# The context attention loop and the plain attention loop of layer 1 joined in one block

**Profiler page.** One profiled execution on the slowest core, in us unless ns is written; L12 is line 12 of the kernel. 1 busy time (PEld: TensorE's weight loads), 2 busy tenths in 40 slices (PEclk: granted clock), 3 DMA queues, 4 the chain that ended last, 5 costly groups with the idle time before them and its releaser, 6 DMA issues. The chain is left out here.

```text
span 726.3 us, 18741 instructions
## 1 busy us (share of the span) xinstructions
PE 632.3 (87%) x6069; PEld 545.1 (75%) x6069; DVE 626.6 (86%) x1928; ACT 546.8 (75%) x1477; POOL 501.7 (69%) x605
## 2 busy tenths in 40 slices
PE   2545699999999999998667999999999999985896
PEld 1434589999999899997456888888888888874465
DVE  5988799989999999998588999999999999984587
ACT  6962599998998899888435877788888888873741
POOL 2655488778877888788345788887778778773351
PEclk9755999999999999999969999999999999997899
DMA  8501011111111111111021000000000000000001
GB/s 316 165 0 37 16 30 32 31 33 36 31 32 34 35 31 32 31 37 32 8 2 23 9 9 9 9 9 9 9 8 9 9 9 9 9 10 29 1 16 44
DMA packets 36479, 22.54 MB, mean 31 GB/s; under 512 B 10912, under 2 KB 34592, under 8 KB 36128
## 3 DMA queue, kind: packets, MB, share of 16 engines
q1 hardware_dynamic: 36384, 21.35, 10.3%
HBM read 20.29 MB, written 1.05 MB: 29 GB/s over the span
## 5 line engine op out<-in xcount | busy, mean ns | idle before, releaser
L1673 DVE SCALAR_TENSOR_TENSOR rope_b<-ps,w_xkv,const 64x256 f32<-64x256 f32 x256 | 123.7, 483 | 8.2
L1770 POOL TENSOR_TENSOR qkT<-rope_a,qkT 128x512 f16<-128x512 f32 x64 | 74.2, 1159 | 53.8 <-ACT qkT L1591 49.1
L1482 PE MATMUL ps<-hT,w_fqkv 128*128 128x256 f16 x768 | 96.9, 277 | 1.7 <-DVE hT L246 1.5
L1763 POOL TENSOR_TENSOR rope_a<-rope_a,rope_b 128x512 f32<-128x512 f32 x64 | 81.4, 1272 | 9.5 <-DVE rope_b L1673 9.5
L1482 PEld LDWEIGHTS ps<-hT,w_fqkv 128*128 128x128 f16 x768 | 76.3, 100 | 11.4 <-DVE hT L246 1.9
L1208 DVE CUSTOM_DVE_ANT_0 prob<-ps,mask,small 128x192 f32<-128x192 f32 (+1 forms) x128 | 56.7, 480 | 16.0 <-issue 14.4
L945 PE MATMUL ps<-probT,vpair 128*128 128x128 f16 (+1 forms) x768 | 63.5, 232 | 4.4 <-DVE oT L1227 4.4
L1061 ACT ACTIVATE prob<-prob,neg_max 128x192 f32<-128x192 f32 (+1 forms) x128 | 64.0, 501 | 3.3 <-DVE neg_max L1208 3.3
L1338 POOL TENSOR_TENSOR rope_b<-rope_b,qk_raw 128x512 f32<-128x512 f32 x32 | 40.7, 1271 | 35.2 <-DVE qk_raw L1183 35.2
L945 PEld LDWEIGHTS ps<-probT,vpair 128*128 128x128 f16 x768 | 55.9, 98 | 8.9 <-issue 5.7
L1669 DVE SCALAR_TENSOR_TENSOR rope_a<-ps,w_xkv,const 128x256 f32<-128x256 f32 x128 | 61.3, 479 | 1.3 <-PE ps L1482 0.8
(11 more groups left out here) (230 smaller groups left out, 1818.0 us busy)
## 6 DMA issues: line engine op xcount, KB each, us to landing
w_fo<-in_L_xattn_wq SPq DMA_DIRECT2D x2, 1024.0 KB, 9.2
w_fo<-in_L_xattn_wo SPq DMA_DIRECT2D x2, 1024.0 KB, 5.5
piece<-in_L_ffn_wq SPq DMA_DIRECT2D x16, 128.0 KB, 2.1
piece<-in_L_ffn_wk SPq DMA_DIRECT2D x16, 128.0 KB, 2.2
piece<-in_L_ffn_wv SPq DMA_DIRECT2D x16, 128.0 KB, 2.2
piece<-in_L_ffn_wo SPq DMA_DIRECT2D x16, 128.0 KB, 2.0
piece<-in_L_ffn_we SPq DMA_DIRECT2D x32, 64.0 KB, 1.9
x<-in_x SPq DMA_DIRECT2D x2, 512.0 KB, 5.7
```

Source lines behind the costliest of these rows:

```text
L1482: last = nc.tensor.matmul(bank(j % 2, 256 * i, 256 * i + 256), m.w_fqkv[:, w, c, i, bass.ds(h * HD, HD)], hT[:, a, c, bass.ds(b * S, S)], ...
L1673: nc.vector.scalar_tensor_tensor(out=rope_b[to, j % 2, cols], in0=bank(j % 2)[of, cols], scalar=bias[of, i, h:h + 1], in1=sinT[of], op0=AL ...
L1763: nc.gpsimd.tensor_tensor(rope_a[:, j % 2], rope_a[:, j % 2], rope_b[:, j % 2], ALU.add).then_inc(s["rope"], 1)
L1770: nc.gpsimd.tensor_tensor(m.qkT[:, j % 2, 1], rope_a[:, j % 2], m.qkT[:, j % 2, 0], ALU.subtract).then_inc(s["qlo"], 1)
```

**Old kernel.**

| what | value |
|---|---|
| time, median of 3 runs | 728.6 us (727.91 to 728.91) |
| the profiled execution, its own time | 728.1 us |
| its span | 726.3 us |
| TensorE matmul busy | 632.3 us (87%) |
| VectorE busy | 626.6 us (86%) |
| ScalarE busy | 546.8 us (75%) |
| GpSimd busy | 501.7 us (69%) |
| mean granted TensorE clock | 0.946 |

**Task.**

```python
def reference(x, ctx_2048, ...):
    ...                                  # layer 0
    x = x + _L1_xattn_ref(_layernorm(x), ctx_2048, ...)        # 16 query heads, 4 kv heads, 64 context keys + 256 own
    x = x + _L1_ffn_ref(_layernorm(x), ...)
    return x

def _L1_ffn_ref(hidden_states, ...):     # hidden_states: (4, 256, 256); 16 heads of 128
    a = _attention(_layernorm(hidden_states, ln1_w, ln1_b), wq, bq, wk, bk, wv, bv, wo, bo)   # rotary, causal
    h = hidden_states + a
    m = _moe(_layernorm(h, ln2_w, ln2_b), w_gate, we1, be1, we2, be2)
    return h + m
```

**Change tried.** One block does both attentions. The second loop's functions carry the prefix f_ and are otherwise those of before, with other buffers and banks: the transposed probabilities in bank 3 in place of 5, the output projection in bank 5 in place of 6, the V projection in bank 6 in place of 2. Batch 0's statistics, rows, transposes and first projections (heads 0 and 1) are issued among the last seven groups of the context loop; heads 2 and 3 follow around its last output projections. The transposes and halves of batches 1, 2 and 3 are issued in the plain loop's groups 0, 2 and 5. The subtraction for the low halves of the normalised rows moves from VectorE to GpSimd. The feature vectors, the mask and the bias are loaded or built during the context loop. The core of the diff:

```diff
+            def f_turn(b):
+                pe.wait_ge(f["rows"], 2 * b + 2)
+                done(pe, f["hi"], 4 * b - 4 if b > 1 else 0)
+                for c in range(C):
+                    for t in range(2):
+                        at = 256 * c + P * t
+                        last = nc.tensor.transpose(ln_bank[b][:, at:at + P], ln_rows[b][:, t, c * P:(c + 1) * P],
+                                                   m.ident)
+                last.then_inc(f["turned"], 1)
...
+            def f_project(n, j):
+                b, h, k = n // G, heads(n) + j, 4 * n + j
+                if b == 0:
+                    pe.wait_ge(s["wlo"], 4 * h + 4)
+                if n % G == 0 and j == 0:
+                    pe.wait_ge(f["lo"], b + 1)
+                done(pe, f["ra"], 2 * k - 2)
...
+            def f_out_project(n, j):
+                h, k = heads(n) + j, 4 * n + j
+                pe.wait_ge(f["olo"], k + 1)
+                pe.wait_ge(f["ohi"], k + 1)
+                if k == 0:
...
+            def f_slots(n, first, last):
+                for j in range(4):
+                    f_prob_turn(n, j)
+                    if not (last and j == 3):
+                        f_score(n + (j + 1) // 4, (j + 1) % 4)
+                    if not (first and j == 0):
+                        f_out_project(n - (j == 0), (j - 1) % 4)
+                    f_attend(n, j)
+                    for b in range(1, B):
+                        if n == early_turn[b] and j == 1:
+                            f_turn(b)
+                    if not last:
+                        f_project(n + 1, j)
+                        f_v_project(n + 1, j // 2, j % 2)
...
+                    if n == N - 2 and j == 2:
+                        pe.wait_ge(s["vlo"], 3 * N)
+                        f_turn(0)
+                    if n == N - 1 and j == 0:
+                        pe.wait_ge(s["khi"], N)
+                        pe.wait_ge(s["klo"], N)
+                        f_project(0, 0)
+                    if n == N - 1 and j == 1:
+                        pe.wait_ge(s["qhi"], 2 * N)
+                        pe.wait_ge(s["qlo"], 2 * N)
+                        f_project(0, 1)
+                    if n == N - 1 and j == 2:
+                        pe.wait_ge(f["hi"], 4)
+                        f_v_project(0, 0, 0)
+                        f_v_project(0, 0, 1)
...
+            pe.wait_ge(s["ra"], 2 * N)
+            pe.wait_ge(s["rb"], 2 * N)
+            f_score(0, 0)
             attend(N - 1, 3)
+            f_project(0, 2)
             out_project(N - 1, 2)
+            f_v_project(0, 1, 0)
+            f_v_project(0, 1, 1)
             out_project(N - 1, 3)
-
+            f_project(0, 3)
+            pe.wait_ge(s["phi"], 4 * N)
+            pe.wait_ge(s["plo"], 4 * N)
+            pe.wait_ge(s["ohi"], 4 * N)
+            pe.wait_ge(s["olo"], 4 * N)
+            f_slots(0, True, False)
+            for n in range(1, N - 1):
+                f_slots(n, False, False)
+            f_slots(N - 1, False, True)
+            f_out_project(N - 1, 3)
...
+            def f_hi(b, c):
+                act.wait_ge(f["turned"], b + 1)
+                done(act, f["lo"], b)
+                src, cols = ln_bank[b][:, 256 * c:256 * c + 256], slice(256 * b, 256 * b + 256)
+                nc.scalar.activation(hT[:, 0, c, cols], src, ACT.Identity, scale=ln_gain[:, c:c + 1],
+                                     bias=ln_shift[:, c:c + 1]).then_inc(f["hi"], 1)
+                nc.scalar.activation(ln_full[:, c], src, ACT.Identity, scale=ln_gain[:, c:c + 1],
+                                     bias=ln_shift[:, c:c + 1]).then_inc(f["hi"], 1)
...
+                    if n == N - 2 and j == 3:
+                        act.wait_ge(s_vec, 48)
+                        f_hi(0, 0)
+                        f_hi(0, 1)
+                    if n == N - 1 and j == 2:
+                        f_qk_hi(0, 0)
+                    if n == N - 1 and j == 3:
+                        f_v_copy(0, 0)
...
+            f_exponent(0, 0)
+            f_qk_hi(0, 1)
             out_hi(N - 1, 3)
-
+            f_prob_norm(0, 0)
...
+            def f_stats(b, t):
+                nc.vector.bn_stats(m.stats[:, 2 * b + t, :], x[:, 2 * b + t, :]).then_inc(f["stats"], 1)
+            def f_var(b):
+                dve.wait_ge(f["stats"], max(4, 2 * b + 2))
+                for T in (2 * b, 2 * b + 1):
+                    nc.vector.bn_aggr(m.meanvar[:, T, :], m.stats[:, T, :]).then_inc(f["var"], 1)
+                dve.wait_ge(f["var"], 2 * b + 2)
+                var = m.meanvar[:, 2 * b:2 * b + 2, 1]
+                nc.vector.tensor_scalar(roots[:, b, 0], var, 1e-5, None, ALU.add).then_inc(f["eps"], 1)
+                nc.vector.tensor_scalar(roots[:, b, 1], var, 1.0 + 1e-5, 1e-10, ALU.mult, ALU.add).then_inc(f["eps"], 1)
+            def f_rows(b, t):
+                T = 2 * b + t
+                dve.wait_ge(f["root"], b + 1)
+                done(dve, f["turned"], rows_free[b])
+                nc.vector.tensor_scalar(ln_rows[b][:, t], x[:, T, :], m.meanvar[:, T, 0:1], roots[:, b, 1, t:t + 1],
+                                        ALU.subtract, ALU.mult).then_inc(f["rows"], 1)
...
+                    if n == 1 and j % 2:
+                        f_stats(3, j // 2)
+                    if n == 3 and j == 1:
+                        f_var(3)
+                    if n == 4 and j % 2:
+                        f_rows(3, j // 2)
+                    if n in (2, 6, 7) and j % 2:
+                        f_inner({2: 1, 6: 2, 7: 3}[n], j // 2)
...
+            def early_rows(n, j):
+                if n in (N - 7, N - 6) and j % 2:
+                    f_stats(j // 2, n - (N - 7))
+                if n == N - 5 and j % 2:
+                    f_var(j // 2)
+                if n in (N - 4, N - 3) and j == 1:
+                    f_rows(0, n - (N - 4))
+                if n in (N - 4, N - 3) and j == 3:
+                    f_stats(2, n - (N - 4))
+                if n == N - 2 and j == 3:
+                    f_var(2)
+                    f_rows(1, 0)
+                    f_rows(1, 1)
+                if n == N - 1 and j == 0:
+                    f_inner(0, 0)
+                    f_inner(0, 1)
+                    dve.wait_ge(s_bias, 32)
+                    nc.vector.tensor_scalar(f_bias, f_bias, WS, None, ALU.mult).then_inc(s_wsbias, 1)
+                    dve.wait_ge(s_wsbias, 1)
+                if n == N - 1 and j == 1:
+                    dve.wait_ge(s["qT"], 2 * N)
+                    f_rope(0, 0, 0)
+                    f_rope(0, 0, 1)
+                if n == N - 1 and j == 2:
+                    f_rope(0, 1, 0)
+                    f_rope(0, 1, 1)
...
+            f_row_max(0, 0)
+            f_rope(0, 2, 0)
             out_lo(N - 1, 3)
-
+            f_row_inv(0, 0)
+            f_rope(0, 2, 1)
...
+            def f_root(b):
+                pool.wait_ge(f["eps"], 2 * b + 2)
+                nc.gpsimd.tensor_tensor(roots[:, b], roots[:, b],
+                                        m.neg_half[:, 0:4].rearrange("p (k t) -> p k t", k=2), ALU.pow).then_inc(f["root"], 1)
+            def f_lo(b):
+                pool.wait_ge(f["hi"], 4 * b + 4)
+                cols = slice(256 * b, 256 * b + 256)
+                nc.gpsimd.tensor_tensor(hT[:, 1, :, cols], ln_full, hT[:, 0, :, cols], ALU.subtract).then_inc(f["lo"], 1)
...
+                    for b in range(1, B):
+                        if n == early_turn[b] + 1 and j == 0:
+                            f_lo(b)
...
+                    if n == N - 1 and j == 0:
+                        f_lo(0)
+                        f_root(2)
+                    if n == N - 1 and j == 2:
+                        f_rope_sum(0, 0)
+                        f_qk_lo(0, 0)
...
+                    if n == N - 5 and j == 3:
+                        f_root(0)
+                    if n == N - 4 and j == 1:
+                        f_root(1)
...
+            f_rope_sum(0, 1)
+            f_qk_lo(0, 1)
             split_piece(N - 1, 3)
...
-PARTS = (layer0_attention, layer0_ffn, layer1_ctx_attention, layer1_attention, layer1_moe)
+PARTS = (layer0_attention, layer0_ffn, layer1_attentions, layer1_moe)
```

More of the change, by code:

```diff
@@ L843, in _, with f_load @@
             sp.wait_ge(s_turned, 16)
+            sp.wait_ge(s["ksq"], N)
+            sp.dma_start(out_bias, m.io["L1_ffn_bo"].partition_broadcast(P)).then_inc(s_ob, 16)
+            sp.wait_ge(s["wlo"], 4 * N - 2)
+            def f_load(n):
+                for i, w in enumerate((up, down)):
+                    sp.dma_start(m.piece[:, i, 0:P], w[:, n // 2, bass.ds((n % 2) * P, P)]).then_inc(f["load"], 16)
+            f_load(0)
+            for n in range(1, N):
+                sp.wait_ge(f["wlo"], 2 * n)
+                f_load(n)
+            with nc.allow_non_contiguous_dma(reason="feature vectors, one number per partition"):
+                for dst, k in ((m.fcols[:, 22:24], "ln2_w"), (m.fcols[:, 24:26], "ln2_b")):
```

(192 more changed lines are left out.)

523 lines of the change are left out of this document (139 added, 384 removed).

**Estimate beforehand.** Prediction: TensorE bounds both loops, but not the gap between them. Terms: 19.5 - 3.5 - 2.0 - 1.0 = 13.0 us saved, 728.6 - 13.0 = 715.6 us; predicted 715.5 us, range 709.5 to 721.0 us.

**Outcome.** The edit saved 0.99% of the run time.

| what | before | joined |
|---|---|---|
| time, median | 728.58 us (727.91 to 730.78, 6 runs) | 722.61 us (718.69 to 723.84, 6 runs) |
| the profiled execution, its own time | 728.1 us | 721.12 us |
| its span | 726.3 us | 719.3 us |
| joined over before, ratio | | 0.9901, 95% interval 0.9884 to 0.9919 |

The joined kernel is faster by 6.0 us, less than half of the 13.0 us that were forecast, and outside the range. The two traces show where the rest went. The first probability transpose of the plain loop now begins at 370.33. The columns are those of the earlier trace rows, and the first fence is of the joined kernel.

The account below looks back on a forecast made before the run.

Parts of the forecast that it names:

- The gap: Between the context loop's last probability transpose and the plain loop's first: 33.53 us becomes about 14 us, 19.5 us saved.
- The end of the context loop: Before 353.34, 5.2 us of new TensorE work charged at 3.5 us; VectorE's new statistics and rows at 1 us.
- The plain loop: Twelve transposes enter the full plain loop at 0.66 us for four, charged at 2.0 us.
- The way to a slower time: New waits in seven context groups, 0.3 us in each of 64 plain slots (19 us): about 735 us; slower, chance 0.05.

**Why the prediction had the direction and missed the size.**

The forecast was 13.0 us saved; the medians show 6.0 (728.58 to 722.61 us) and the spans of the two traces 7.0. The gap gave more than forecast, and the plain loop took back far more.

**The gap: right, a little timid.** Between the loops, from the last probability transpose of the context loop to the first of the plain loop, the forecast said that the barrier and the serial normalisation leave the path, that about 9.7 us of TensorE work and 4 us of waits stay, and that 19.5 us are saved. The gap fell from 33.53 to 10.57 us, 22.96 saved: 8.86 us of TensorE work and 1.7 us of idle time, at a granted clock of 1.00 where it had been 0.80.

**The end of the context loop: right within a microsecond.** It charged 3.5 us for 5.2 us of early TensorE work and 1 us for VectorE; measured 5.22 us, all of it in the last five slots. The statistics and rows of batches 0 to 2 that VectorE does earlier in that loop cost less than 0.1 us. The cause is not TensorE's work alone, as the forecast's 3.5 to 1 had it. With TensorE's three early pieces (projections and V of heads 0 and 1) moved ahead of the attention product, where it waited, the last three context slots became 0.94 us shorter only, since VectorE's row maxima stayed 5.81 us apart around head 0's rotary step. The gap grew by 2.58 us, 1.62 of them behind a wait of 2.51 us, where the granted clock was 0.57 for 4 us, and the kernel was slower (723.87 us).

**The plain loop: the step that failed.** The forecast charged it "0.66 us for four" transposes, "2.0 us", which is TensorE's work alone, and for VectorE it looked only at the context loop. The plain loop grew by 9.2 us from its first to its last transpose (273.29 to 282.47), 8.50 of them in groups 0 to 8, where batches 1 to 3 are normalised. This is the main cause of the miss: the loop cost 7.2 us more than it was charged, where 6.0 us (by the spans) to 7.0 us (by the medians) were missing in all. The other terms nearly cancel, which is luck: the gap gave 3.5 us more than forecast, the end of the context loop cost 0.7 more, and 1.6 us (1.20 ahead of it, 0.36 behind the plain loop) stood in no term. With VectorE's inserts left out groups 0 to 8 gave back 2.20 us, with GpSimd's three subtractions left out 3.27 us, with both 5.58 us, after taking off one slow slot that lay ahead of the edits. About 2.9 us stay with what was kept (added transposes, the power function, ScalarE's copies, new banks and places of tables) and were not separated.

**The mechanism.** Each head slot is a chain through all engines: score, row maximum on VectorE, exponential and row sum on ScalarE, the sum's reciprocal on VectorE, normalisation on ScalarE, transpose on TensorE. In the kernel before it closes just within the 4.24 us of TensorE's work: in groups 2 to 4 TensorE already waits up to 0.22 us for a slot's probabilities, in groups 5 to 14 at most 0.07. An instruction put into a queue ahead of a link of the chain, or ahead of what such a link waits behind, can then make the slot longer, though that engine is busy only 79% of the time (GpSimd, 124.14 of 157.49 us). Head slot 1 of group 1 is the case: GpSimd's 1.16 us subtraction ran ahead of its rotary sum, ScalarE waited 1.73 us for the sum instead of 0.19, its exponential stood behind that copy, and the slot took 5.35 us instead of 4.24. Not every insert costs its length: VectorE's inserts added 5.30 us of busy time and cost 2.20. That the place counts is shown: with the same three subtractions set behind the rotary sum instead of ahead of it, 2.32 of the 3.27 us came back at the same GpSimd busy time and that slot took 4.25 us. (The kernel took 719.47 us, with an interval that overlaps the joined kernel's.) The forecast took a TensorE busy share of 99% to mean that only TensorE's work costs in the loop; the other engines had little slack as well, in the order in which they are queued. The Trainium skill, Perfetto Trace Analysis, section Optimization Strategy, says that where the most-contended engine changes over time, interleaving those regimes may improve performance. The trace agrees: between the loops VectorE was the busiest engine (25.74 of 33.53 us) and in them TensorE, and 22.96 us of the gap went. It also shows the price: 14.4 us (5.22 + 8.50 + 0.68) of that were paid back inside the two loops.

**The way to a slower time** that the forecast named was that a reordering costs 0.3 us in each of the 64 plain slots. It did not come. In groups 9 to 15, which have the new banks and places of the tables but no insert, the slots took 116.48 us against 115.80, 0.68 us in 27 slots. The cost sits mostly where the inserts are.

**What to carry to other kernels.**

When work is moved out of a serial gap into a loop that is full, price it on every queue that it enters and not only on the busiest engine. For each insert, look in the timeline at what stands next in that queue and who waits for it, and put the insert behind the instruction that others wait for. Here, GpSimd, with a fifth of its time free, still passed on a 1.16 us insert almost in full in two of three places (slots 1 of groups 1 and 6, 1.1 us longer each) until the insert stood one place later.

**What the runs showed of the hardware.**

**The same VectorE instruction took 0.41 or 1.06 us.** Joined kernel, plain loop group 2:
```profile
416.45 0.41 DVE L1560 TENSOR_SCALAR h<-x,meanvar,small 128x256 f32<-128x256 f32 x1
...
424.94 1.27 POOL L1805 TENSOR_TENSOR rope_a<-rope_a,rope_b 128x512 f32<-128x512 f32 x1 [0.27 <-DVE rope_b L1574]
425.30 1.06 DVE L1560 TENSOR_SCALAR h<-x,meanvar,small 128x256 f32<-128x256 f32 x1
```
The slow one began while GpSimd's 1.27 us addition ran and ended at 426.36, 0.15 us after it. Of the eight of these, six overlapped a GpSimd instruction that was running or starting; they took 0.54 to 1.06 us, and each ended 0.15 us after that instruction. The other two began as one ended and took 0.40 and 0.41. In the kernel before, in a block where GpSimd was idle, eight of the same shape took 0.41 us each. VectorE's statistics (BATCH_NORM_STATS2, 128x256) took 0.42 us in all eight cases of the joined kernel, one of them wholly under a GpSimd addition. The four VectorE inserts that met GpSimd's additions in the plain loop (0.89 to 1.06 us) stood in head slots 3, and slot 0 of the groups after them (3, 5, 7 and 8) took 4.91 to 5.09 us. With all of VectorE's inserts left out these four slots took 4.28 to 4.50 us, 2.68 us less together, which is more than the 2.20 us of the whole stretch; how much of it is the stretching and how much the instruction itself was not taken apart. The Trainium skill, SBUF — State Buffer, section Who interferes with whom, says that a VectorE instruction in a two-port mode, which a tensor_scalar can enter, and a GpSimd instruction exclude each other, and that the later one is blocked until the other is done. The trace agrees for the four of the six that began second; the other two began 0.05 and 0.07 us ahead of GpSimd's instruction and ended behind it all the same.

**TensorE's clock sometimes fell to half behind a short wait.** With the projections moved ahead of the attention product, TensorE waited 2.51 us; from 364 to 368 us the granted clock was then 0.57, and six score matmuls took 1.17 us instead of 0.66. After a wait of 2.00 us in group 0 it fell where VectorE's inserts and GpSimd's subtractions were both left out (0.73 over 6.3 us) and not in the joined kernel, which has the same wait at the same place. Near 76 us the kernel before waited 3.40 us and kept 1.00, and the joined kernel waited 3.64 us and got 0.66 over 5 us. The two levels are 1.2 and 2.4 GHz. The wider spread of the joined kernel (718.69 to 723.84 us) may come in part from such falls, which were worth 1 to 2 us each in these traces; that was not tested.
